# Residual added by accumulating DMAs in the down projection of a fused attention and FFN layer

**Trace summary.** How to read it: one execution, slowest core, us unless ns; L and a number is a source line. 1 busy time by engine, 2 the same in 40 slices (tenths; PEclk the granted TensorE clock), 3 DMA queues, 4 the chain that set the end, 5 groups by cost and what they waited for, 6 DMA issues and landing times.

```text
span 1522.3 us, 23721 instructions; the slowest of 8 cores (1518.2 to 1522.3 us)
## 1 busy us (share of the span) xinstructions
PE 1477.5 (97%) x8330; PEld 722.4 (47%) x8330; DVE 801.3 (53%) x1344; ACT 394.5 (26%) x528; POOL 305.1 (20%) x270
## 2 busy tenths in 40 slices
PE   3999999999999999999999999999999999999999
PEld 2644555555555444344444444444444444444444
DVE  5835444444455677776767767676776111211111
ACT  3763665666665000211111121111111000000000
POOL 1110010000010100444444444444443100000000
PEclk8999999999999999899999999999999999999999
DMA  9962465221272884644444444444444999349110
GB/s 273 296 123 58 81 90 87 44 46 33 45 122 76 202 202 126 56 48 45 45 43 42 43 45 48 47 43 42 43 43 48 110 106 121 114 60 124 52 56 28
DMA packets 75762, 127.66 MB, mean 84 GB/s; under 512 B 46144, under 2 KB 48768, under 8 KB 70912
## 3 DMA queue, kind: packets, MB, share of 16 engines
q0 software_dynamic: 17856, 58.73, 36.4%
q1 hardware_dynamic: 57792, 67.42, 15.2%
HBM read 233.08 MB, written 16.78 MB: 164 GB/s over the span
## 4 chain that ended last, share of the span: by engine, by line
PE 94%; DMA 2%; DVE 2%; issue 1%; ACT 0%; POOL 0%; SPq 0%; DVEq 0%; ACTq 0%; POOLq 0%
PE PS L1489 38%; PE PS L1568 22%; PE PS L1296 7%; PE PS L1482 7%; PE PS L1375 4%; PE PS L1351 4%; PE PS L1305 4%; PE PS L1315 4%; PE PS L1260 3%; DMA WST<-wkva 1%; PE PS L1324 1%; DMA X<-xq 1%; PE PS L1338 0%; DVE X2T L987 0%; DVE BNSb L727 0%
## 5 line engine op out<-in xcount | busy, mean ns | idle before, releaser
L1117 ACT ACTIVATE P<-PS,NEGB 128x1024 bf16<-128x1024 f32 x192 | 169.9, 900 | 116.9 <-PE PS L1351 106.6
L1489 PE MATMUL PS<-X2T,W 128*128 128x512 bf16 x768 | 180.9, 379 | 0.0
L1050 DVE TENSOR_TENSOR OB<-PS,DSC 128x512 f32<-128x512 f32 (+2 forms) x33 | 22.3, 676 | 276.4 <-PE PS L1568 215.6
L1568 PE MATMUL PS<-WDa,FUSE 128*128 128x512 fp8e4 (+2 forms) x816 | 166.2, 366 | 0.0
L1568 PEld LDWEIGHTS PS<-WDa,FUSE 128*128 128x128 bf16 x816 | 77.9, 98 | 88.3
L1489 PEld LDWEIGHTS PS<-X2T,W 128*128 128x128 fp8e4 x768 | 75.2, 98 | 90.6
L1296 PE MATMUL PS<-XQT,WQ 128*128 128x512 bf16 x512 | 116.7, 379 | 0.5 <-DVE NEGB L800 0.5
L1482 PE MATMUL PS<-WO,OT 128*128 128x512 bf16 x480 | 103.8, 379 | 0.0
L1197 ACT ACTIVATE SIL<-CG,CF 128x512 bf16<-128x512 f32 x72 | 51.8, 721 | 189.8 <-DVE CG L1020 124.6
L1489 PE MATMUL PS<-X2T,WSa 128*128 128x512 bf16 x384 | 92.4, 384 | 3.6 <-DVE X2T L987 3.6
L1489 PE MATMUL PS<-T,WSa 128*128 128x512 bf16 x384 | 92.3, 384 | 3.5 <-DVE T L926 3.5
(11 more groups left out here) (158 smaller groups left out, 2034.1 us busy)
## 6 DMA issues: line engine op xcount, KB each, us to landing
W<-gu POOLq DMA_DIRECT2D x48, 512.0 KB, 8.8
WQ<-wq POOLq DMA_DIRECT2D x16, 512.0 KB, 6.5
X<-xo SPq DMA_DIRECT2D x8, 1024.0 KB, 8.4
WO<-wo POOLq DMA_DIRECT2D x16, 512.0 KB, 8.1
RES<-xq SPq DMA_DIRECT2D x8, 1024.0 KB, 6.3
res_scr<-RES SPq DMA_DIRECT2D x8, 1024.0 KB, 5.6
RB<-res_scr SPq DMA_DIRECT2D x32, 256.0 KB, 6.1
out<-OB SPq DMA_DIRECT2D x31, 256.0 KB, 2.5
```

The source lines that it names most:

```text
L1117: e.activation(p_ap(gs, off, w), A(PS, (gs % 2) * 1024 + off, [[4096, 128], [512, 2], [1, w]]), AFT.Exp, bias=NEGB[:, h % 2:h % 2 + 1], sc ...
L1489: mm = e.matmul(bank(ffn_bank(u, which)), weights[:, c * 128:(c + 1) * 128], moving(c), start=(first and c == 0), stop=(c == 7), skip_grou ...
L1568: mm = e.matmul(bank(b, lo, hi), FUSE[:, c * 1024 + t * 128:c * 1024 + (t + 1) * 128], wd(db, c, lo, hi), start=(c == 0), stop=(c == 47), ...
```

**Timings so far.**

| | before |
|---|---|
| median of 3 runs | 1523.38 us |
| lowest run | 1522.3 us |
| profiled execution | 1523.84 us, span 1522.3 us on core 1 |
| TensorE busy | 1477.5 us (97%) |
| VectorE (DVE) busy | 801.3 us (53%) |
| GpSimd (POOL) busy | 305.1 us (20%) |
| matmuls of the down projection (L1568) | 166.2 + 83.0 + 83.0 us |
| DVE scaling (L1050) | 22.3 us, 33 times |
| GpSimd's DMA queue (q0) | 58.73 MB, 36.4% of 16 engines' span |
| SyncE's DMA queue (q1) | 67.42 MB, 15.2% |

**Computes.**

```
x = x + attn(layernorm(x))            # latent K/V, RoPE, causal softmax, output projection
h = layernorm(x)
gate = silu((h @ gate_w_fp8) * gate_scale)
up   = (h @ up_w_fp8) * up_scale
out  = x + ((gate * up) @ down_w_fp8) * down_scale
# x: (4, 2048, 2048) f32; gate_w, up_w: (2048, 6144); down_w: (6144, 2048)
```

**Change tried.** The residual tiles are stored in the output tensor itself, and the scratch tensor and its reloads are gone. DVE only multiplies by the scale. GpSimd then issues a DMA for each block that adds the block in SBUF to what stands in the output. The output blocks have four SBUF buffers in place of three, and DVE reuses one when the DMA that read it has ended. The loads of weight group 3 are issued between the accumulations of blocks 16 and 17.

```
@@ sync_prog
-            e.dma_start(out=res_d.ap()[t * 128:(t + 1) * 128, :], in_=RES[t % 4][:, :]).then_inc(d_spill[t % 4], 16)
+            e.dma_start(out=out_d.ap()[t * 128:(t + 1) * 128, :], in_=RES[t % 4][:, :]).then_inc(d_spill[t % 4], 16)
...
-        for m in range(32):
-            db, t = divmod(m, 8)
-            if m >= 4:
-                e.wait_ge(v_out, m - 3)
-            e.dma_start(out=RB[m % 4][:, :],
-                        in_=res_d.ap()[t * 128:(t + 1) * 128, db * 512:(db + 1) * 512]).then_inc(d_rb[m % 4], 16)
-            if m >= 3:
-                q = m - 3
-                e.wait_ge(v_out, q + 1)
-                e.dma_start(out=out_d.ap()[(q % 8) * 128:(q % 8 + 1) * 128, (q // 8) * 512:(q // 8 + 1) * 512],
-                            in_=OB[q % 3][:, :]).then_inc(d_ob[q % 3], 16)
...
@@ gpsimd_prog
         for k in range(6):
             load_wd(2, k)
-        e.wait_ge(t_d, 16)
-        for k in range(6):
-            load_wd(3, k)
+        for i in range(4):
+            e.wait_ge(d_spill[i], 32)
+        for m in range(31):
+            db, t = divmod(m, 8)
+            if m == 17:
+                e.wait_ge(t_d, 16)
+                for k in range(6):
+                    load_wd(3, k)
+            e.wait_ge(v_out, m + 1)
+            e.dma_start(out=out_d.ap()[t * 128:(t + 1) * 128, db * 512:(db + 1) * 512], in_=OB[m % 4][:, :],
+                        accum_op=Op.add).then_inc(d_ob[m % 4], 16)
+        e.wait_ge(v_out, 32)
+        e.dma_start(out=out_d.ap()[896:1024, 1536:1536 + CUT], in_=OB[3][:, 0:CUT],
+                    accum_op=Op.add).then_inc(d_ob[3], 16)
+        e.wait_ge(v_out, 33)
+        e.dma_start(out=out_d.ap()[896:1024, 1536 + CUT:2048], in_=OB[3][:, CUT:512],
+                    accum_op=Op.add).then_inc(d_end, 16)
@@ vector_prog
         for m in range(32):
             db, t = divmod(m, 8)
-            if m >= 3:
-                e.wait_ge(d_ob[m % 3], 16 * (m // 3))
+            if m >= 4:
+                e.wait_ge(d_ob[m % 4], 16 * (m // 4))
             for part, (b, lo, hi) in enumerate([(7, 0, CUT), (0, CUT, 512)] if m == 31 else [(4 + m % 4, 0, 512)]):
                 e.wait_ge(t_d, m + 1 + part)
-                chain(e.tensor_mul(OB[m % 3][:, lo:hi], bank(b, lo, hi), DSC[:, db * 512 + lo:db * 512 + hi]))
-                e.wait_ge(d_rb[m % 4], 16 * (m // 4 + 1))
-                e.tensor_add(OB[m % 3][:, lo:hi], OB[m % 3][:, lo:hi], RB[m % 4][:, lo:hi]).then_inc(v_out, 1)
+                e.tensor_mul(OB[m % 4][:, lo:hi], bank(b, lo, hi),
+                             DSC[:, db * 512 + lo:db * 512 + hi]).then_inc(v_out, 1)
```

More of the change, by code:

```diff
@@ L175, in build_nc @@
     out_d = nc.dram_tensor("out", [1024, 2048], F32, kind="ExternalOutput")
-    res_d = nc.dram_tensor("res_scr", [1024, 2048], F32, kind="Internal")
     es = contextlib.ExitStack()
@@ L254, in build_nc @@
     WD = [at("WDa", 24576, FP8, o_kb), at("WDb", 24576, FP8, o_xqt)]
-    RB = [at(f"RB{i}", 512, F32, o_ksq + 2048 * i) for i in range(4)]
-    OB = [at(f"OB{i}", 512, F32, o_wv + 2048 + 2048 * i) for i in range(3)]
+    OB = [at(f"OB{i}", 512, F32, o_ksq + 2048 * i) for i in range(4)]
     OUTB = at("OUTB", 2048, F32, o_bc)
@@ L324, in build_nc @@
     d_dn = [sem(f"d_dn{i}") for i in range(2)]
-    d_rb = [sem(f"d_rb{i}") for i in range(4)]
-    d_ob = [sem(f"d_ob{i}") for i in range(3)]
+    d_ob = [sem(f"d_ob{i}") for i in range(4)]
     d_end = sem("d_end")
@@ L564, in sync_prog @@
         e.dma_start(out=DSC[:, :], in_=A(dsc_d, 0, [[0, 128], [1, 2048]])).then_inc(d_dsc, 16)
-        for m in range(32):
-            db, t = divmod(m, 8)
-            if m >= 4:
-                e.wait_ge(v_out, m - 3)
-            e.dma_start(out=RB[m % 4][:, :],
-                        in_=res_d.ap()[t * 128:(t + 1) * 128, db * 512:(db + 1) * 512]).then_inc(d_rb[m % 4], 16)
-            if m >= 3:
-                q = m - 3
-                e.wait_ge(v_out, q + 1)
-                e.dma_start(out=out_d.ap()[(q % 8) * 128:(q % 8 + 1) * 128, (q // 8) * 512:(q // 8 + 1) * 512],
-                            in_=OB[q % 3][:, :]).then_inc(d_ob[q % 3], 16)
[L576 to L583, removed]
+        for i in range(4):
+            e.wait_ge(d_ob[i], 128)
         e.wait_ge(d_end, 16)
-        for i in range(3):
-            e.wait_ge(d_ob[i], 16 * len(range(i, 32, 3)))
     def gpsimd_prog(e):
```

**Forecast.** TensorE was taken to bound the down projection, at 10.4 us per block. The sum was 1523.4 + 18 (gap) + 2 (end) + 1.5 (clock) = 1545 us, range 1528 to 1558 us.

**After the run.** Run time went up by 1.5%.

The changed kernel took 1546.18 us (1545.59 to 1579.21, 4 runs). Against the kernel before the ratio is 1.0152, 95% interval 1.0123 to 1.0181: about 23 us slower (1523.4 x 0.0152), interval 19 to 28 us. Executions disturbed by a slower state of one die are left out of every ratio.

What follows compares the result with a forecast made beforehand.

Steps and rivals of the forecast that it cites:

- The main cause: Down projection: block 0's accumulation stands behind weight loads in GpSimd's queue, so block 8 can't start; about 18 us lost.
- The size of the gap: Down projection: loads end near 1285 to 1288 us, TensorE resumes near 1289 us, about 18 us lost.
- The clock: Down projection, after the gap: a falling clock may cost 1 to 2 us, entered as 1.5 us.
- The end: End of the kernel: a GpSimd issue with a landing of about 4 us replaces 1.6 us, plus 2 us.
- No gain from the lighter DVE and the missing reloads: Down projection: taking away the DVE add and reloads gains nothing, except about 0.5 us behind the last matmul.
- No second gap at the third group of loads: Down projection: the third group, issued one block later, has eight blocks' time, so no second gap is expected.

**Why the prediction was right in time and partly wrong in its terms.**

The change has GpSimd add each scaled block to the residual in the output by an accumulating DMA. I forecast 1545 us, 1.4% slower, and the kernel took 1546.18 us, ratio 1.0152 (1.0123 to 1.0181). Between the two profiled cores the down projection lost 15.4 us, 13.4 us of it one gap of TensorE, and the time behind the last matmul 6.1 us: 21.5 of 21.7 us. Direction and main mechanism were right. That the sum came within 1.2 us is luck: the gap was put 4.6 us too high and the end 4.1 us too low, and the two errors cancelled. The step that failed is the end of the kernel: it had only the landing of a last transfer in it, and nothing for GpSimd's late leaving.

**The main cause: right.** The accumulations stand in GpSimd's DMA queue behind twelve weight loads. Block 0's was issued at 1215 us and landed 68 us later, when the loads were through; its SBUF buffer, so block 4's eviction, so block 4's PSUM bank were held until then, and TensorE stood for 13.4 us before block 8 on the slowest core. Two runs show it. With six of the twelve loads issued behind the first four accumulations, same bytes, the gap was gone on all cores and the kernel was 0.45% over before in place of 1.52%. With plain stores in place of accumulations, in the same queue, and so without the residual in the result, the gap stayed (9.5 to 11.9 us over the cores, against 9.7 to 13.6 us): it is the place in the queue, not the adding. The Trainium skill, "DMA: Bandwidth & Descriptors", section "Queues, rings and completion order", says that each DMA engine takes turns between the queues that have work. The traces agree: before, SyncE's stores of blocks 0 to 4, issued beside the same loads in another queue, landed after at most 43.6 us, early enough for TensorE. I misread one line on the way: the wait of 13.53 us that ends at 1258.13 us was for block 1's store, since there were three buffers then; DVE's wait for block 0's was 14.38 us. The conclusion does not change.

**The size of the gap: over.** I put it at 18 us, as if the loads ended at 1285 to 1288 us. They ended at 1281 us: the last landed 101.1 us after its issue before and 86.7 us after, so 14 us came back and not the 10 us that I had worked out from the share in a quiet stretch. That the missing reloads and stores gave it back fits the traces: SyncE's queue took 20 us of the 16 engines' time before (18.0% of the stretch from 1188 to 1300 us) and 3 us in the changed kernel (3.1%, 1188 to 1286 us). No run tested it alone. The gap was 13.4 us.

**The clock: right.** I added 1.5 us for a clock that falls in the gap, a term that none of the rows shown before the change priced. The granted clock went from 2.4 to 1.2 GHz while TensorE stood, and was still at 1.2 GHz for the first 3 to 4 us of work; the down projection lost 15.4 us in all with a gap of 13.4 us, so 2 us for the low clock and the edges of the gap.

**The end: the step that failed.** I allowed 2 us for GpSimd in place of SyncE at the last store, by the landing of a small load of GpSimd. The landing was indeed short, 2.7 us against 1.6 us. But the time behind the last matmul grew from 3.1 to 9.2 us, 6.1 us, and for the last 5.5 us of it no transfer was under way. The missing term is GpSimd's own leaving. In the kernel before, GpSimd was through long before the end, and its leaving was hidden. With that kernel unchanged but for GpSimd waiting until the last eviction, and issuing nothing, this time was 10.5 us and the kernel 0.61% slower (0.39 to 0.84). With the last block alone given back to SyncE and DVE, so that GpSimd's last issue came some 9 us ahead of the last eviction, it was 2.9 us again, though the kernel's time of 1544.73 us does not differ clearly from that of the whole change, since the gap was longer (12.2 to 16.7 us).

**No gain from the lighter DVE and the missing reloads: right.** With both causes taken away (six loads behind the first four accumulations, the last block back with SyncE and DVE) and the accumulations kept for 31 blocks, the ratio to before was 1.0004 (0.999 to 1.0018). DVE had been waiting for TensorE for most of this stretch, so its 0.69 us additions were hidden.

**No second gap at the third group of loads: right.** Issued one block later than before, they held no one up; the changed kernel has one stop only.

Open: how long GpSimd takes to leave is not one number. The time behind the last matmul was 9.2 to 10.7 us with accumulations, 11.1 to 11.2 us with plain stores and 10.5 us with no DMA of GpSimd at the end; no run tells why, nor what GpSimd does in that time. Why the gap was 12 to 17 us in the kernel with only the last block changed is open too.

**What to carry to other kernels.**

Before work moves to another engine's DMA queue, look at what stands in that queue when the first transfer comes: a small store behind twelve large loads waits for all of them, and it holds its buffer, and what waits for that buffer, for as long. Issue bulk loads that are needed late behind the small transfers that free buffers. And let GpSimd finish early, so that its last instruction is not the last of the program: a margin of some 9 us ahead of the last eviction was enough here, and a smaller one was not tried.

**What the runs showed of the hardware that I had not expected.**

- GpSimd's leaving of the program costs 6 to 8 us when it comes last: the time from the last matmul to the end was 3.1 us when it left early, 9.2 to 11.2 us when it left last, 10.5 us with a wait as its only late instruction.
- An accumulating DMA of 128 rows of 2 KB from SBUF into DRAM takes 2.0 us of all 16 engines where a plain store of the same block by GpSimd takes 0.7 us, and 576 packets in place of 320 for four blocks; its issue takes GpSimd 0.85 us and not 0.54 us. It lands in 4.3 us in a quiet stretch, the plain one in 2.4 us.
